# A Mamba chunk's front: projection, copy, convolution and table-load slots moved

**Profile.** One profiled execution on the slowest core, in us unless ns is written; L12 is line 12 of the kernel. 1 busy time (PEld: TensorE's weight loads), 2 busy tenths in 40 slices (PEclk: granted clock), 3 DMA queues, 4 the chain that ended last, 5 costly groups with the idle time before them and its releaser, 6 DMA issues. The chain is left out here.

```text
span 740.3 us, 16701 instructions; the slowest of 8 cores (731.8 to 740.3 us)
## 1 busy us (share of the span) xinstructions
PE 597.2 (81%) x5976; PEld 356.5 (48%) x5976; DVE 553.5 (75%) x1132; ACT 424.1 (57%) x1168; POOL 291.1 (39%) x304
## 2 busy tenths in 40 slices
PE   5968899999977988998867989878757945185998
PEld 2545578998873333333222443325333213173886
DVE  3976678888865778779989999998883494646633
ACT  1487777777753745555774556663467924524431
POOL 0400011111111378777879899894461000001432
PEclk9978899999988688788685999999975977586999
DMA  9220000000002000000000000000399400000000
GB/s 237 87 87 2 3 3 4 5 4 4 4 3 60 0 1 0 1 0 0 0 1 0 0 1 1 0 1 0 77 279 328 103 0 1 1 0 2 1 2 15
DMA packets 13065, 24.47 MB, mean 33 GB/s; under 512 B 3248, under 2 KB 7984, under 8 KB 12976
## 3 DMA queue, kind: packets, MB, share of 16 engines
q1 hardware_dynamic: 12976, 23.34, 11.1%
HBM read 23.07 MB, written 0.26 MB: 32 GB/s over the span
## 5 line engine op out<-in xcount | busy, mean ns | idle before, releaser
L1215 POOL TENSOR_TENSOR hc<-hh,cb 128x512 f32<-128x512 f32 x126 | 164.4, 1329 | 13.8 <-ACT cb L1124 8.2
L992 PE MATMUL ps_y<-hc,ident 128*128 128x512 f32 x256 | 149.4, 689 | 9.1 <-POOL hc L1215 7.6
L1117 ACT ACTIVATE ps_a<-dt,a_neg 128x512 f32<-128x512 f32 x128 | 88.3, 690 | 46.9 <-DVE hh L1384 43.9
L1384 DVE TENSOR_TENSOR_SCAN hh<-ps_a,bx 128x512 f32<-128x512 f32 x64 | 76.0, 1211 | 14.6 <-ACT ps_a L1117 14.1
L500 POOL TENSOR_TENSOR hf<-og,tc 128x62 f32<-128x62 f32 (+2 forms) x66 | 21.1, 320 | 160.1 <-ACT tc L482 113.2
L992 PEld LDWEIGHTS ps_y<-hc,ident 128*128 128x128 f32 x256 | 49.9, 211 | 68.9 <-POOL hc L1215 47.4
L1384 DVE TENSOR_TENSOR_SCAN hh<-ps_a,state,bx 128x512 f32<-128x512 f32 x64 | 77.8, 1261 | 0.7 <-ACT ps_a L1117 0.5
L1333 DVE TENSOR_TENSOR bx<-uu,ps_r 128x1536 f32<-128x1536 f32 x31 | 53.6, 1730 | 4.6 <-PE ps_r L902 4.5
L1191 POOL TENSOR_TENSOR bx<-uu,b 128x512 f32<-128x512 f32 x31 | 39.4, 1270 | 29.6 <-ACT b L1104 27.3
L398 PE MATMUL ps_o<-h,wq 128*128 128x32 f16 (+3 forms) x1216 | 48.5, 178 | 0.0
L431 PE MATMUL ps_if<-h,wq 128*128 128x64 f16 (+1 forms) x1024 | 41.0, 194 | 5.5 <-DVE h L530 1.3
(11 more groups left out here) (445 smaller groups left out, 1416.8 us busy)
## 6 DMA issues: line engine op xcount, KB each, us to landing
g_h<-in_h1T SPq DMA_DIRECT2D x1, 4096.0 KB, 28.6
g_h<-in_h2T SPq DMA_DIRECT2D x1, 4096.0 KB, 37.6
w_f<-in_w_f SPq DMA_DIRECT2D x2, 1024.0 KB, 11.3
w_ada<-in_w_ada SPq DMA_DIRECT2D x1, 1536.0 KB, 6.2
xT<-in_xT SPq DMA_DIRECT2D x2, 512.0 KB, 8.3
wx<-in_Wx SPq DMA_DIRECT2D x2, 512.0 KB, 9.3
wh<-in_Wh SPq DMA_DIRECT2D x1, 1024.0 KB, 10.4
w_in<-in_w_in SPq DMA_DIRECT2D x1, 1024.0 KB, 6.1
```

The source lines that it names most:

```text
L992: nc.tensor.matmul(ps_y[:, c, :], ident[:, :], hc[:, c, :], start=False, stop=n == DS - 1, skip_group_check=True).then_inc(S["y"], 1)
L1117: nc.scalar.activation(ps_a[:, i % 2, :], dt[:, j, c, :], ACT.Exp, scale=a_neg[:, c, n:n + 1]).then_inc(S["ab"], 1)
L1215: nc.gpsimd.tensor_tensor(hc[:, c, :], hh[:, r % 2, c, :], cb[:, r % 3, :], ALU.mult).then_inc(S["hc"], 1)
L1384: nc.vector.tensor_tensor_scan(hh[:, r % 2, c, :], ps_a[:, i % 2, :], bx[:, r % 2, c, :], state[:, n, c:c + 1] if j else 0.0, ALU.mult, AL ...
```

**Starting point.**

| what | value |
|---|---|
| median of 3 runs | 747.9 us (746.6 to 760.15) |
| profiled execution | 742.07 us, span 740.3 us |
| VectorE (DVE) busy | 553.5 us, 75% |
| TensorE (PE) busy | 597.2 us, 81% |
| ScalarE (ACT) busy | 424.1 us, 57% |
| GpSimd (POOL) busy | 291.1 us, 39% |
| scans of chunk 0 | 64, 1211 ns each, 14.6 us idle before them, 14.1 us of it put down to ACT ps_a |
| the same scans, first and last start | 253.2 and 396.1 us |

**Task.**

```python
def _mamba_forward(x, norm_w, W_in, conv_w, conv_b, W_x, w_dt, b_dt, A_log, D_param, W_out):
    xn = _rmsnorm(x, norm_w)
    xz = xn @ W_in                       # 256 -> 1024
    x_proj, z = jnp.split(xz, 2, axis=-1)
    xc = _causal_depthwise_conv(jnp.swapaxes(x_proj, 1, 2), conv_w, conv_b)   # 4 taps
    xc = jax.nn.silu(jnp.swapaxes(xc, 1, 2))
    ssm_params = xc @ W_x                # dt_raw, B (16), C (16)
    dt = jax.nn.softplus(dt_raw * w_dt + b_dt)
    A_bar = jnp.exp(dt[..., None] * A)
    Bx = dt[..., None] * Bp[:, :, None, :] * xc[..., None]
    ...
    h = a * h + bx                       # scan over 1024 positions, 16 states
    y = jnp.sum(h * c[:, None, :], axis=-1)
    ...
    y = (y + xc * D_param) * jax.nn.silu(z)
    return y @ W_out + residual
```

**Patch.** Of chunk 1's front, TensorE's projections 1 to 3 move from slots 8, 11, 14 to 10, 13, 16, and ScalarE's copies from 8, 11, 15, 19 to 9, 12, 15, 18. Tile 0's four taps start at slot 10 for 9, and the two halves of tile 1's convolution are at 19 and 21 for 17 and 19. The two table loads stand at the end of the slot ahead of their first use's slot, or, for the second, in slot 56 ahead of two exponentials.

```diff
--- before.py
+++ after.py
@@ -724,8 +724,8 @@
     SQ, MS, RSTD = -8, -7, (-6, 5)
     XN_AT = 6
     BY_POOL = (2, 3)
-    XPROJ, XP = (5, 8, 11, 14), (8, 11, 15, 19)
-    CONV = ((9, 12, 16, 20), (9, 17, 22, 26))
+    XPROJ, XP = (5, 10, 13, 16), (9, 12, 15, 18)
+    CONV = ((9, 12, 16, 20), (10, 19, 22, 26))
     CV = ((20, 24, 28, 32), (16, 24, 28, 32))
     XC = ((20, 24, 28, 32), (18, 25, 29, 33))
     BC, DTB = (33, 31), (38, 38)
@@ -1036,10 +1036,13 @@
                             act.wait_ge(S["conv"], conv_done(0, c))
                             nc.scalar.activation(xc[:, c, :], fbank(0, c), ACT.Silu, scale=2.0,
                                                  bias=conv_h[:, c, DCONV + 1:DCONV + 2]).then_inc(S["xc"], 1)
+                    if t == CV[j][0] - 1 and j:
+                        act.preload_act_table_set("exp_and_others")
+                    if t == LN[0] - 1 and j:
+                        act.preload_act_table_set("natural_log_exp_and_others")
                     if t in CV[j] and j:
                         c = CV[j].index(t)
                         if c == 0:
-                            act.preload_act_table_set("exp_and_others")
                             act.wait_ge(S["ms"], j + 1)
                         if c >= 2:
                             act.wait_ge(S["xc"], j * CI + c - 1)
@@ -1062,8 +1065,6 @@
                     for c in at(EXP, t) if j else ():
                         exponential(j, c)
                     for c in at(LN, t) if j else ():
-                        if c == 0:
-                            act.preload_act_table_set("natural_log_exp_and_others")
                         logarithm(j, c)
 
                 def size(c):
```

**Outcome.** Change in run time: +1.3%.

The changed kernel took 754.2 us, median of 26 runs, against 746.4 us for the kernel before beside it; the ratio is 1.0133, 95% interval 1.0097 to 1.0169. The ratio leaves the disturbed runs of both kernels out, the medians do not. The medians differ by 7.8 us. In the profile its slowest core spans 750.6 us, 10.3 us more than before.

The account below looks back on a forecast made before the run. VectorE, ScalarE and TensorE pace each other in chunk 0's scans; VectorE's 14.6 us of decay waits, 2% of 747.9 us, cap the gain. Terms -2 + 2.3 + 1.5 - 2 + 1.3, about +1 us, gave 749 us, range 743 to 754.

Parts of the forecast that it names:

- convolution's second half: Tile two's convolution in chunk 0's scans: its second half waits for the next C row, delaying the bias copy, about 1.3 us lost.
- third copy: ScalarE's copy in front of the table load, waiting behind the C broadcast where VectorE already starves: about 2.3 us lost.
- first copy: ScalarE's first projection copy, moved to slot 9: the held-back decay and the C row go ahead of it, about 2 us gained.
- second copy: ScalarE's copy at slot 12, its projection behind the C broadcast: waits 0.44 + 2.28 us more, covered by taps.
- fourth copy: Projection at slot 16, copied at slot 18: a wait similar to the third's, 1 to 2 us exposed, summed as 1.5.
- B row behind slot 22's scan: Tile two's convolution, moved out of the way of a B broadcast, gives back most of VectorE's 2.00 us wait.
- late table load: The late table load moves ahead of two exponentials and swaps one short wait for another: 0.
- load at slot 15: ScalarE's table load at slot 15 is issued where it was before the change; no time of its own in the sum.

Follow-up runs that it names:

- later profiles of both kernels: Whole change and kernel before, each run again without edit on the second chip: ratios to the kernel before 1.0103 and 1.0008, stretch 143.5 and 137.4 us.
- six later profiles: One profile per follow-up run: four partial put-backs or lone moves, the whole change, the kernel before; ratios to the kernel before 0.9979 to 1.0103.

**Why the prediction was wrong, though it had most of the mechanism.**

The main cause: TensorE's later projections and tile 1's later convolution finish only after ScalarE asks for their results. The second and third projection now follow a C row broadcast, which starts only after ScalarE's b copy (its copy of the B row), and ScalarE's next step after that b copy is the copy of the projection. The fourth follows a B row and a state product that both need the cb row (ScalarE's copy of the C row), which ScalarE writes one slot before it copies the projection. The convolution's second half stands behind two state products and the C row, which TensorE still has to work off when ScalarE arrives. So ScalarE stands still with the decays and the C row queued behind it, and VectorE's scans and GpSimd's products starve. With both TensorE moves put back and everything else of the change kept, the ratio fell from 1.0103 to 0.9979, and the scans of chunk 0 took 134.5 us from the first to the last start in place of 143.5. The projections are 6.2 us of those 9.0, the convolution 2.9 us.

The step that failed is the sum. It weighed gains of 4 us against losses of 5.1 us and so came to 1 us slower, 749 us in a range of 743 to 754. The measured change is 1.33% of 746.4 us, or 9.9 us, and the median of 754.2 us is just above the range. The losses were sized too small, most of all the 1.3 us for the convolution's second half, which measured 3.5 to 4.4 us; only the third copy's 2.3 us was right on the cores at the higher clock. The gain at the first copy was half of what was forecast. Idle time of VectorE, in us:

| term | forecast | higher clock, before to after | slowest cores, before to after |
|---|---|---|---|
| first copy | -2 | 2.81 to 1.70: -1.11 | 3.19 to 2.06: -1.13 |
| second copy | 0 | 0 to 0.53: +0.53 | 0 to 1.15: +1.15 |
| third copy | +2.3 | 1.51 to 3.89: +2.38 | 1.51 to 5.51: +4.00 |
| fourth copy | +1.5 | 0 to 2.22: +2.22 | 0 to 2.55: +2.55 |
| B row behind slot 22's scan | -2 | 1.74 to 0: -1.74 | 2.00 to 0: -2.00 |
| convolution's second half | +1.3 | 0.28 to 3.82: +3.54 | 0.86 to 5.23: +4.37 |
| sum | +1.1 | +5.82 | +8.94 |
| stretch of chunk 0's scans | | 137.4 to 143.4: +6.0 | 142.9 to 151.1: +8.2 |

The higher clock is core 4 of the later profiles of both kernels, at 0.93; the slowest cores are those of the first profiles, at 0.77 and 0.78. The sums miss the stretch by a little, as some later waits moved too (on the slowest cores slot 29's fell from 1.97 to 0.93 us).

- **Direction: right. Mechanism: right for the copies, in part for the convolution.** Copies that wait behind the C row, and a bias copy that waits for the convolution's second half, were forecast and are there.
- **The first copy, to be copied one slot later, was to gain 2 us: right in kind, half in size.** It gained 1.1 us. The decay that went ahead was won; the next one still stood behind the copy.
- **The second copy's wait was to be covered by taps: not quite.** The copy was to wait 2.7 us, the C row and the projection (0.44 + 2.28 us), and waited 3.75 us. The sum left out the state product between the two, which put the projection 1.05 us later. It reached VectorE with 0.5 to 1.2 us.
- **The third copy, ahead of the table load, was to cost 2.3 us: right at the higher clock, too small at the lower.** The copy waited 2.27 us at 0.93, and 2.70 us on three of the four cores at 0.78, where slot 17's wait rose by 2.8 us. On the slowest core the projection's matmuls ran to 3.47 us and the copy waited 3.90 us, 4.0 us of added wait at slot 17.
- **The fourth copy was to cost 1 to 2 us: too small.** In the later profile of the change, at 0.92 to 0.94, the copy waited 5.1 to 5.4 us. The forecast took a wait like the third's. But the projection's slot 16 opens a row, so it stands behind a B row and a product of GpSimd with a C row that ScalarE copies only at slot 17, one slot before it asks for the result. With the projections moved and the fourth copy left at slot 19 it waited 0.2 to 0.3 us.
- **The convolution was to give 2 us back and lose 1.3 us: the net came out with the other sign.** The second half lost 3.5 to 4.4 us. The forecast had it wait for the C row. The C row did not wait for ScalarE; TensorE was busy with what stood ahead of it, and after ScalarE's b copy it still had two state products, the C row and the half convolution to do, 4.6 us without a gap, so that the bias copy waited 4.88 us. The 2 us that came back were luck in part: only six of the eight cores of the first profile had this wait, and with the convolution and the projections at their old slots and the rest of the change kept, seven of eight cores are without it. Putting the convolution back in the changed kernel takes 2.8 us off the stretch.
- **The late table load, 0: right.** It moved a wait: 0.64 and 1.81 us before the scans of slots 57 and 58 became 2.06 and 0.39 us. The load at slot 15 is issued where it was, behind the copy.
- **The clock adds to it.** In the first two profiles the kernel before had two cores at a granted clock of 0.77 to 0.78 while chunk 0 was scanned, the change four. At that clock the stretch took 142.9 and 143.5 us before and 148.3 to 151.6 us after; on cores at 0.93 it went from 137.4 to 143.4 us. The waits are made of matmul times, and the four matmuls of a half convolution take 2.27 us at the lower clock and 1.88 us at the higher. Of the 10.3 us between the two profiled spans, 8.2 us is the stretch; the slowest core after also started it 6.1 us later (259.3 against 253.2 us), with 0.83 against 0.92 granted in the first 240 us, and was 4.0 us shorter behind it. Whether the change has a part in where the clock falls was not settled; in the later profile of the change every core had 0.92 to 0.94 in the stretch.

Two rules of the Trainium skill bear on this. Its page "PSUM — Partial Sum Buffer", section "Engine vs sequencer instructions", has ScalarE's queue as strict FIFO and matmuls starting and completing in program order. By that rule a copy that waits holds back decays that are ready; the trace agrees: the fourth copy waited 5.44 us, and the decay that VectorE was waiting for ran only after it. Its page "ScalarE: Activation LUTs", section "What ACT_TABLE_LOAD costs", has 1283 ns for a load and a drain on top, 2.66 us in all. The trace has the load at 1.28 us, 0.02 us after the activation before it and 0.01 us ahead of the next, so here moving a load moves 1.3 us and no more.

**What to carry to other kernels.**

Where two engines run in order and exchange results by slot tables, a producer's slot must be read by what stands before it in its own queue, above all anything that waits for the consumer's engine. Write down, for each pair of producer and consumer slots, the chain between them including every other instruction in the producer's queue; if it runs through the consumer engine's previous instruction, the consumer will stall for all of it. Then add up the producer's queue as well: the convolution's wait needed no such dependency, only 4.6 us of matmuls still to do. And judge a producer's and a consumer's slot as a pair: the fourth projection at slot 16 cost its copy 0.2 to 0.3 us at slot 19 and about 5 us at slot 18. Even spacing of slot numbers says nothing of this.

And count how deep the feed is: here two decays, 2.4 us of scans, were all that a stalled ScalarE could lean on.

**What the runs showed of the hardware that was not expected.**

Many of the waits repeat to a few hundredths of a microsecond over cores and chips (slot 17's scan waited 3.89 us on core 4 with the whole change and 3.90 us on another chip with the convolution put back). Not all do: with the projections moved alone, slot 13's scan waited 0.53 us on three cores and 2.0 to 2.2 us on five. A change of 6 us in 740 is read from one profile of eight cores, stretch by stretch, where the whole times left an interval of up to 0.9%.

The granted clock in chunk 0's scans was either 0.77 to 0.78 or 0.92 to 0.95 in the first profiles of the two kernels, from core to core within one execution, and 0.90 to 0.96 on every core in the six later profiles, on two chips. The same kernel before took 142.9 us in that stretch at 0.77 and 137.4 us at 0.93, in one execution.
